# A decoder layer with routed experts: token rows scattered to regions per expert inside the decoder loop

## The diff under test

Each expert gets a region of its own in the list, wide enough for all tokens. A row's place is then known once the tiles before it have been counted, so ranks, positions and scatters move into the decoder loop, which gets a fifth lag. GpSimd issues the four scatters of a tile behind the reciprocal roots and the bias addition of the step. Behind the loop each region's tail is padded by 16 scatters of zeros, and a table gives each expert tile its first row. The loop body holds four steps in place of two; the shared expert's hidden width is cut into three pieces in place of four; the zero fills shrink to four.

```diff
@@ loop @@
-        HEAD_STEPS, LAST = 6, TILES + 4
-        LOOP_END = 30
+        HEAD_STEPS, LAST = 2 * RING, TILES + 5
+        LOOP_END = TILES - RING
...
@@ SyncE: zero fills, expert rows @@
-                if live(i, 0):
-                    if i == 0:
-                        sp.wait_ge(S["zero_ready"], 1)
-                    sp.dma_start(fill[:, bass.ds(t.n * ZERO_COLS, ZERO_COLS)], zeros[:]).then_inc(S["zero_in"], 16)
+                if i is not None and HEAD_STEPS - N_FILLS <= i < HEAD_STEPS:
+                    at = (i - HEAD_STEPS + N_FILLS) * ZERO_COLS
+                    sp.wait_ge(S["zero_ready"], 1)
+                    sp.dma_start(fill[:, at:at + ZERO_COLS], zeros[:]).then_inc(S["zero_in"], 16)
...
-                    free(sp, sent[k], t * (16 * TOPK))
...
-                sp.dma_start(row_in[:, k], sorted_dram[bass.ds(n * P, P), :]).then_inc(ex_row_loaded[k], 16)
+                start = nc.sync.value_load(row_start[0:1, bass.ds(n, 1)], min_val=0, max_val=EMPTY_AT + EMPTY_ROWS - P)
+                sp.dma_start(row_in[:, k], sorted_dram[bass.ds(start, P), :]).then_inc(row_loaded[k], 16)
...
@@ TensorE @@
+            def ranks(t):
+
+                pe.wait_ge(S["seen_ready"], t.n + 1)
+                free(pe, S["exp_route"], t.n + 1)
+                at = slice(EXPERTS, 2 * EXPERTS)
+                mm(ps_c[:, at], before[:], member[:, t.slot], start=True, stop=False)
+                mm(ps_c[:, at], ones_b[:], seen[:, t.slot], start=False, stop=True).then_inc(S["rank_mm"], 1)
...
+                if live(i, 4):
+                    alone(pe, S["x2_t_sb"], d.n + 1, S["pe_waited"])
+                if live(i, 5):
+                    ranks(e)
...
-            pe.wait_ge(S["onehot_ready"], 2)
-            for bank, left in ((ps_b, ones_b), (ps_a, before)):
-                for k in range(TOPK):
-                    last = mm(bank[:], left[:], onehot[:, :, k], start=(k == 0), stop=(k == TOPK - 1))
...
-                    for j in range(4):
-                        last = mm(ps_a[:, 0:DIM], hidden_t[:, (c - 1) % 2, j], ws2[:, j], start=(j == 0), stop=(j == 3))
+                    for j in range(3):
+                        k = min(P, SHARED - j * P)
+                        last = mm(ps_a[:, 0:DIM], hidden_t[0:k, (c - 1) % 2, j], ws2[0:k, j], start=(j == 0), stop=(j == 2))
...
-            pe.wait_ge(S["pos_ready"], 1)
             for i in range(RING):
+                if i == 1:
+                    entries_to_rows()
                 shared_step(0, i, i)
...
@@ GpSimd @@
+            def scatter(t):
+                alone(pool, S["pos_ready"], t.n + 1, S["pool_waited"])
+                alone(pool, S["routed"], t.n + 1, S["pool_waited"])
+                for j in range(TOPK):
+                    g.indirect_dma_start(out=sorted_dram, out_offset=bass.IndirectOffsetOnAxis(ap=pos[:, t.ring, j:j + 1], axis=0),
+                                         in_=x2[:, t.ring], in_offset=None).then_inc(sent[t.ring], 16)
...
                     g.tensor_tensor(x1_bp[:, a_.slot], x1[:], bp_bc[:], ALU.add).then_inc(S["x1bp_ready"], 1)
+                if live(i, 5):
+                    scatter(e)
                 if live(i, 4):
-                    pool.wait_ge(S["topidx_ready"], d.n + 1)
-                    g.tensor_copy(chosen[:, bass.ds(d.n, 1), TOPK:2 * TOPK].rearrange("p a k -> p (a k)"), top[:, 0:TOPK])
-                    g.tensor_copy(chosen[:, bass.ds(d.n, 1), 0:TOPK].rearrange("p a k -> p (a k)"), top_idx[:, 0:TOPK])\
+                    alone(pool, S["topidx_ready"], d.n + 1, S["pool_waited"])
+                    g.tensor_copy(x2[:, d.ring, DIM:DIM + TOPK], top_idx[:, 0:TOPK])
+                    g.tensor_copy(x2[:, d.ring, DIM + TOPK:DIM + 2 * TOPK], top[:, 0:TOPK])
+                    g.tensor_copy(x2[:, d.ring, DIM + 2 * TOPK:], token_row[:, bass.ds(d.n, 1), :].rearrange("p a k -> p (a k)"))\
                         .then_inc(S["routed"], 1)
...
+            for e in range(EXPERTS):
+                g.indirect_dma_start(out=sorted_dram, out_offset=bass.IndirectOffsetOnAxis(ap=tail[:, e:e + 1], axis=0),
+                                     in_=zeros[:, 0:ROW], in_offset=None).then_inc(S["tails_in"], 16)
...
@@ VectorE, end of the router's chain @@
+                v.tensor_tensor(onehot[:, t.slot], top_idx[:, 0:TOPK].unsqueeze(2).broadcast_to(wide),
+                                iota_e[:].unsqueeze(1).broadcast_to(wide), ALU.is_equal).then_inc(step, 1)
+                yield
+                dve.wait_ge(step, at + 13)
...
+                    v.tensor_reduce(member[:, t.slot], onehot[:, t.slot].rearrange("p k e -> p e k"), axis=X, op=ALU.add)\
+                        .then_inc(step, 1)
+                yield
+                dve.wait_ge(step, at + 14)
+                v.tensor_tensor(seen[:, 1 - t.slot], seen[:, t.slot], member[:, t.slot], ALU.add).then_inc(S["seen_ready"], 1)
+                yield
+
+            def positions(t, i):
...
+                dve.wait_ge(S["rank_mm"], n)
+                v.tensor_tensor(row_of[:], ps_c[:, EXPERTS:2 * EXPERTS], region[:, 0], ALU.add).then_inc(S["rank_read"], 1)
+                yield
...
+                v.tensor_tensor(row_at[:], onehot[:, t.slot], row_of[:].unsqueeze(1).broadcast_to(wide), ALU.mult)\
+                    .then_inc(step, 1)
+                yield
+                dve.wait_ge(step, at + 1)
+                v.tensor_reduce(pos_f[:], row_at[:], axis=X, op=ALU.add).then_inc(step, 1)
+                yield
+                dve.wait_ge(step, at + 2)
+                free(dve, sent[t.ring], t.lap * (16 * TOPK))
+                v.tensor_copy(pos[:, t.ring], pos_f[:]).then_inc(S["pos_ready"], 1)
+                yield
...
-                those((cross_query, b, 2), (router_max, d, 4))
+                those((cross_query, b, 2), (lambda t: positions(t, i), e, 5), (router_max, d, 4))
```

More of the change, by code:

```diff
@@ L50 @@
 SUMS = 2
-ZERO_COLS = 1197
+REGION = TOKENS + P
+EMPTY_ROWS = EXPERTS * P
+EMPTY_AT = EXPERTS * REGION
+ZERO_COLS = 1064
 SUM_ZERO_COLS = 1056
@@ L62, with __init__ @@
 class Tile:
[L65 to L69, removed]
+    def __init__(self, lap, c):
+        self.quad, self.c = lap, c
+        self.n = lap * RING + c
+        self.slot, self.turn = c % 2, lap * 2 + c // 2
+        self.ring, self.lap = c % RING, lap + c // RING
     def later(self, k):
-        return Tile(self.pair, self.c + k)
+        return Tile(self.quad, self.c + k)
 def free(eng, sem, count):
@@ L111, in decoder @@
         iota_e = sb("iota_e", [P, EXPERTS])
-        iota_i = sb("iota_i", [P, PAIR_TILES], I32)
-        iota_t = sb("iota_t", [P, PAIR_TILES])
+        iota_i = sb("iota_i", [P, EXPERTS], I32)
+        tile_i = sb("tile_i", [P, 2], I32)
+        tile_of = sb("tile_of", [P, 2])
+        region_i = sb("region_i", [P, 2, EXPERTS], I32)
+        region = sb("region", [P, 2, EXPERTS])
         neg_half = sb("neg_half", [P, 1])
@@ L211, in decoder @@
         top_idx = sb("top_idx", [P, 8], U32)
-        chosen = sb("chosen", [P, TILES, META])
+        token_row = sb("token_row", [P, TILES, 2])
         token_row_i = sb("token_row_i", [P, TILES, 2], I32)
-        onehot = sb("onehot", [P, TILES, TOPK, EXPERTS], BF16)
+        onehot = sb("onehot", [P, 2, TOPK, EXPERTS], BF16)
+        member = sb("member", [P, 2, EXPERTS], BF16)
+        seen = sb("seen", [P, 2, EXPERTS], BF16)
+        row_of = sb("row_of", [P, EXPERTS])
+        row_at = sb("row_at", [P, TOPK, EXPERTS])
+        pos_f = sb("pos_f", [P, TOPK])
+        pos = sb("pos", [P, RING, TOPK], U32)
         ntile = sb("ntile", [P, EXPERTS])
@@ L219, in decoder @@
         tile_end = sb("tile_end", [P, EXPERTS])
-        tile_base = sb("tile_base", [P, EXPERTS])
-        pos_f = sb("pos_f", [P, TILES * TOPK])
-        pos = sb("pos", [P, TILES, TOPK], U32)
+        skip = sb("skip", [P, EXPERTS])
+        tail_f = sb("tail_f", [P, EXPERTS])
+        tail = sb("tail", [P, EXPERTS], U32)
+        passed = sb("passed", [P, 2, EXPERTS])
+        skipped = sb("skipped", [P, 2, EXPERTS])
+        entry = sb("entry", [P, 2, 2])
+        first_row = sb("first_row", [P, 2])
         eid_f = sb("eid_f", [P, PAIR_TILES])
+        eid = sb("eid", [1, PAIR_TILES], I32)
+        row_start = sb("row_start", [1, PAIR_TILES], I32)
         hit = sb("hit", [P, TOPK])
@@ L248, in decoder @@
         bias_part = prod[0:1, 0, 0:3 * BIASES // 2].bitcast(BF16).rearrange("p (k n) -> p k n", k=3)
[L249 to L254, removed]
+        entry_wide = c_prob[:, 0:4 * P].rearrange("p (w c n) -> p w c n", w=2, c=2)
         row_in = k_blk[:, 1].rearrange("p k h m -> p (k h m)")[:, 0:RING * ROW].rearrange("p (s d) -> p s d", d=ROW)
@@ L258, in decoder @@
         up_silu = flat_k[:, 2 * DIM:2 * DIM + 2 * SHARED].rearrange("p (s w) -> p s w", s=2)
-        hidden = flat_k[:, 2 * DIM + 2 * SHARED:2 * DIM + 4 * SHARED].rearrange("p (s w) -> p s w", s=2)
```

(135 more changed lines are left out.)

110 lines of the change are left out of this document (49 added, 61 removed).

## What the kernel has to compute

```python
x = layernorm(x + self_attention(x))            # per token, 16 heads of 16
x = layernorm(x + cross_attention(x, ctx))      # int8-like rounding of inputs and weights, 16 heads
x = layernorm(x + moe(x))

def moe(x):                                     # 4096 tokens of 256
    scores = softmax(x @ Wg.T)                  # 16 experts in 4 groups
    # the two groups with the largest maxima stay, of them the 4 largest experts
    y = sum over the 4 chosen: score * (silu(x @ W1[e].T) * (x @ W3[e].T)) @ W2[e].T     # width 176
    z = (silu(x @ Ws1.T) * (x @ Ws3.T)) @ Ws2.T                                          # width 352
    return y + z
```

## Baseline

| | |
|---|---|
| time, median of 3 runs | 1249.68 us |
| the profiled execution, its span | 1251.27 us, 1249.5 us |
| mean granted TensorE clock | 0.903 |
| busy: TensorE, VectorE, ScalarE, GpSimd | 79%, 63%, 37%, 54% |
| 160 to 600 us (loop): TensorE, VectorE, GpSimd busy | 343.74, 359.84, 210.72 us of 440 |
| 630 to 826 us (shared pass): the same | 157.25, 54.40, 133.55 us of 196 |
| 826 to 1204 us (expert pass): the same | 367.19, 217.43, 223.23 us of 378 |

### One profiled run, no edit

The page is one execution under the profiler, slowest core; times in us unless marked ns, Lnnn a source line. Parts: engine busy times, 40 slices in busy tenths (PEclk is TensorE's granted clock), DMA queues, the critical chain, the costliest instruction groups (busy, mean ns, idle before and its releaser), DMA issues.

```text
span 1249.5 us, 25132 instructions
## 1 busy us (share of the span) xinstructions
PE 986.0 (79%) x6234; PEld 716.1 (57%) x6265; DVE 783.2 (63%) x2586; ACT 460.8 (37%) x1219; POOL 672.9 (54%) x824
## 2 busy tenths in 40 slices
PE   4687677788777787777398888859999999999930
PEld 2455455566555565555265555637777777776720
DVE  4678678888888888887642222226556556555544
ACT  1365365555555555554121111112222222222214
POOL 4544435554445554541166666646666666655644
PEclk9788788988888988886689999979999999999975
DMA  3155511222111222132023343336666666666667
GB/s 102 65 164 186 144 68 45 73 73 73 69 58 55 73 73 73 69 150 79 26 99 136 136 137 131 124 94 106 106 105 106 105 106 106 106 106 100 108 165 268
DMA packets 95166, 130.15 MB, mean 104 GB/s; under 512 B 11370, under 2 KB 81261, under 8 KB 94790
## 3 DMA queue, kind: packets, MB, share of 16 engines
q1 hardware_dynamic: 66958, 89.25, 22.6%
q0 software_dynamic: 26880, 36.32, 17.1%
q10 hardware_dynamic: 1296, 4.19, 0.8%
HBM read 56.76 MB, written 72.96 MB: 104 GB/s over the span
## 4 chain that ended last, share of the span: by engine, by line
PE 42%; DVE 21%; issue 15%; POOL 12%; DMA 6%; ACT 3%; POOLq 0%; DVEq 0%; SPq 0%; ACTq 0%
PE ps_a L703 9%; POOL sorted_rows L982 8%; PE ps_qkv L694 6%; PE ps_score L694 6%; DVE ps_qkv L1126 6%; PE ps_a L606 5%; PE ps_c L572 4%; PE ps_kv L630 3%; PE ps_c L638 2%; DMA xt_in<-in_x_t 2%; DMA sum_rows<-prod,sum_row 2%; DMA out_rows<-k_blk 2%; POOL rstd L928 1%; PE ps_a L566 1%; PE ps_qkv L473 1%
## 5 line engine op out<-in xcount | busy, mean ns | idle before, releaser
L1003 POOL DMA_INDIRECT sum_rows<-prod,sum_row x144 | 223.2, 1550 | 154.1 <-DVE sum_row L1400 106.5
L939 POOL TENSOR_TENSOR prod<-qk 128x256 f32<-128x256 f32 (+3 forms) x128 | 192.4, 1538 | 24.0 <-ACT qk L729 21.7
L982 POOL DMA_INDIRECT sorted_rows<-k_blk,pos_in x128 | 123.8, 967 | 60.9 <-issue 32.1
L729 ACT ACTIVATE k_blk<-ps_kv 128x256 f32<-128x256 f32 x176 | 67.6, 384 | 221.3 <-PE ps_kv L630 221.2
L703 PE MATMUL ps_a<-w,c_prob_t 88*128 x576 | 148.3, 379 | 0.7 <-DVE c_prob_t L1385 0.7
L926 POOL TENSOR_TENSOR veps<-mv,eps 128x1 f32<-128x1 f32 x64 | 12.1, 189 | 241.1 <-DVE mv L1172 221.4
L703 PEld LDWEIGHTS ps_a<-w,c_prob_t 88*128 88x128 f32 x576 | 109.1, 190 | 39.3 <-issue 10.2
L1385 DVE COPY c_prob_t<-ps_c 88x256 f32<-88x256 f32 (+1 forms) x176 | 81.7, 464 | 45.8 <-PE ps_c L638 40.8
L630 PE MATMUL ps_kv<-ident,k_blk 128*128 128x128 f32 x352 | 71.3, 284 | 49.5 <-DMA k_blk<-x_rows 25.9
L1126 DVE TENSOR_REDUCE ps_qkv<-prod 128x16 f32<-128x256 f32 (+3 forms) x128 | 98.7, 817 | 14.6 <-POOL prod L939 11.3
L694 PE MATMUL ps_qkv<-w,k_blk 128*128 x288 | 98.5, 465 | 0.0
(11 more groups left out here) (211 smaller groups left out, 2147.5 us busy)
## 6 DMA issues: line engine op xcount, KB each, us to landing
sorted_rows<-zeros SPq DMA_DIRECT2D x32, 598.5 KB, 3.1
k_blk<-sorted_rows SPq DMA_DIRECT2D x144, 133.0 KB, 2.2
w<-in_w SPq DMA_DIRECT2D x3, 2816.0 KB
w<-sum_rows SPq DMA_DIRECT2D x14, 512.0 KB, 5.5
sum_rows<-zeros SPq DMA_DIRECT2D x8, 528.0 KB, 4.6
xt_in<-in_x_t SPq DMA_DIRECT2D x32, 128.0 KB, 2.4
ctx_in<-in_ctx_t SPq DMA_DIRECT2D x32, 128.0 KB, 2.4
x_in<-in_x SPq DMA_DIRECT2D x32, 128.0 KB, 2.1
```

Of the source, the lines that this page charges most:

```text
L939: last = g.tensor_tensor(products(t, r), q[:, 4 * r:4 * r + 4].unsqueeze(2).broadcast_to(shape), k[:, 0:m].unsqueeze(1).broadcast_to(shape ...
L982: g.indirect_dma_start(out=sorted_dram, out_offset=bass.IndirectOffsetOnAxis(ap=pos_in[:, k, j:j + 1], axis=0), in_=row_in[:, k], in_offse ...
L1003: g.indirect_dma_start(out=sum_dram[c % SUMS], out_offset=bass.IndirectOffsetOnAxis(ap=sum_row[:, k:k + 1], axis=0), in_=down[:, k], in_of ...
```

## Expected

VectorE's in-order list was taken to pace the decoder loop, row scatters the shared pass. Loop +60 us, shared pass −50 and some 10 earlier, zero fills −7, longer body −2: sum −9, 1241 us; range 1216 to 1268 us.

## On the chip

Change in run time: +4.7%.

The changed kernel takes 1307.66 us (median of 4 runs, 1306.19 to 1308.96) against 1249.56 us before: a ratio of 1.0469, 95% interval 1.0444 to 1.0493. It is slower, where faster was forecast. The profiled execution has a span of 1307.1 us and a mean granted clock of 0.842 (before 0.903).

What follows compares the result with a forecast made beforehand.

Steps and rivals of the forecast that it cites:

- GpSimd has room for the scatters in the loop: Decoder loop: GpSimd can take the scatters, some 5.1 us beside the 6.49 us it waits for VectorE in a step.
- the seven new VectorE operations: Decoder loop: two groups of added VectorE operations cost 0.95 to 1 us each, 1.95 us in a step, +60 us.
- The strongest way to the other side: Decoder loop: VectorE's seven operations cost 2.5 us in a step through waits, +78 us, 1259 us; chance of slower overall 0.32.
- the longer loop body: Decoder loop: a body of four steps in place of two changes the time by −2 us.
- fewer zero fills: Queue ahead of the input load that stalls the loop for 21.79 us: fewer fills there give −7 us.
- the shared pass: Behind the loop: a tile takes about 4.4 in place of 5.95 us, −50 us over 32 tiles; start some 10 us earlier.

## Review

### Why the prediction was wrong

The main cause: four scatters ahead of GpSimd's attention products (6.0 us in a step) push these products some 3.5 us later (they start 4.5 to 4.9 us behind the router's `MAX8` in place of 1.1 to 1.3), onto VectorE operations that can't run beside them and stand until they end. In the changed kernel three VectorE operations lost 74 us over the loop in that way: the rounding of the cross-attention's output 43.5 us (1861 in place of 412 ns on average), the multiplication by the row numbers that give each chosen row its place 17.1 us, the cast of these positions 13.4 us. With the scatters behind the products and the row numbers and position sums in PSUM all three waits were gone and the kernel took 1245.4 us in place of 1307.7 us. With the scatters left ahead and the operands in PSUM (and a rounding 257 columns wide, which waited like that of 256) it took 1290.5 us, and with the scatters behind and the operands in SBUF 1283.2 us. Against the kernel without waits, the three operations then take 76.5 us longer in the changed kernel, 48.2 and 34.1 us longer in these two, and the kernels take 62.3, 45.1 and 37.8 us longer: the time goes with the waits. With the scatters ahead, PSUM operands and the rounding on ScalarE the kernel took 1294.3 us, and the next product of two SBUF tensors waited instead (60.5 in place of 11.6 us): it is no matter of one operation.

The Trainium skill, page "SBUF — State Buffer", section "Who interferes with whom", has the rule: VectorE and GpSimd share one pair of SBUF ports, which VectorE needs for copies, casts and scalar operations in their two-port form, and for two SBUF inputs beside a GpSimd instruction that reads SBUF; the later of the two is blocked. The traces agree with it: held were a scalar operation (up to 2.9 us), a cast and two products of SBUF tensors, while reductions and operations with a PSUM operand kept their durations. The page "VectorE: DVE Perf Modes" of the Trainium skill, section "Mode 2×_2P", allows that form for an odd width that is the same in source and destination. The trace agrees here too: with 257 columns the rounding waited as with 256 (57.4 and 55.8 us).

Step by step:

- That GpSimd has room for the scatters in the loop: right as a sum of busy time and wrong as a conclusion. It counted how long GpSimd idles in a step (6.49 us before) and not where its other work would move. This is the step that failed. The idle stretch lay behind the products; the change puts the scatters ahead of them. Waits of VectorE for the products stood at nothing in the sum and measured 74 us.
- That the seven new VectorE operations, which count the choices and work out the places of the rows, cost 1.95 us in a step, +60 us: about right by itself. With the waits taken away a step takes 19.6 us on average, 18.8 us without the stall at the turn of the loop, against 17.07 us before: 1.8 us more. The seven take 1.4 us of that themselves. In the changed kernel a step takes 22.2 us with the stall.
- The strongest way to the other side was put at 1259 us, by waits of half a microsecond in a step for GpSimd or for the rank product, with which TensorE counts the rows ahead of a tile. The waits for the rank product were 3.7 us over the whole loop. The waits for GpSimd came, at 2.4 us in a step, and not where VectorE waits for a result of GpSimd: none of the held operations reads what the products write.
- That the longer loop body gives 2 us: wrong in sign. VectorE stands still for 3.0 us at each of four turns of the loop, 12.1 us in all, where the kernel before loses 0.3 us at each of eleven, 3.3 us. The kernel before with four steps in a body has no such stall and took 0.27% longer; so something else of the change, alone or with the longer body, brings it. What, stays open. One trace of it may be the DMA queue that the page of the profile calls `q14 instruction`: 43 packets in the changed kernel, 17 before, 22 before with four steps in a body. That this is the stall is not shown.
- That fewer zero fills shorten the stall on the input load by 7 us: did not happen, 22.32 in place of 21.79 us, though 4 fills stand in place of 32. What the load waits for stays open.
- That the shared pass takes 4.4 us for a tile and starts 10 us earlier relative to the loop, −60 us: right, and a little more than forecast. A tile takes 4.21 us in place of 5.93 (the forecast has 5.95), and from its first product to the expert pass it is 148 in place of 203 us, −55 us. The pass starts 2.8 us behind the last choice of experts in place of 14.0 us, −11 us more.

The sum shows the same. With the waits away the kernel lies at 1245.4 us, 4 us from the 1241 us forecast, and the waits account for the difference of 62 us. That the rest comes so near is in part luck: the loop without waits costs 61 us more than before, where the forecast's terms make 51 us, and what follows it saves 67 us, where they make 60 us.

TensorE's clock is no rival for the main part. Between 200 and 560 us TensorE waits 86.5 us for the attention output in the changed kernel, 50.9 us before, and its mean granted clock there is 0.75, between its two levels of 1.2 and 2.4 GHz, against 0.90; the transposes of that output take 447 in place of 300 ns each. But with the scatters behind the products the clock was still 0.80 and the transposes took 403 ns, and the kernel was as fast as before. How much of the 62 us the step from 0.80 to 0.75 makes is not shown.

### What to carry to other kernels

Before work is put into an engine's idle time, look which of its instructions move, and what runs on the other engines at their new place: between GpSimd and VectorE that means the operations of VectorE with two SBUF inputs, and its SBUF to SBUF casts and scalar operations. Such a wait hides inside the duration of an operation, so compare the mean duration of each shape before and after; the view of waits stays silent. Move the blocker, or give every operation in its reach an operand in PSUM (shown here for a product and a cast); freeing one operation hands the wait to the next.

The sign stood already in the trace of the kernel before: two roundings of the same shape from the same line, one beside an addition of GpSimd, one in the pipeline's last steps, where GpSimd idles.

```profile
410.55 0.73 POOL L959 TENSOR_TENSOR x_bp<-x,bp_bc 128x256 f32<-128x256 f32 x1
...
410.75 0.67 DVE L1121 TENSOR_SCALAR x_round<-x,x_inv 128x256 f32<-128x256 f32 x1
...
600.35 0.35 DVE L1121 TENSOR_SCALAR o_round<-mix,o_inv 128x256 f32<-128x256 f32 x1
```

The first takes 0.67 us in place of 0.35 and ends 0.14 us behind the addition. No run moved that addition, so this one is read and not tested; but a shape with two durations in one trace is the place to ask what another engine does beside it.

### What the runs showed of the hardware

- A held VectorE operation is sometimes let in between two of GpSimd's queued products and sometimes not. With the scatters behind the products the cast of the positions ended with the third of four (1.41 us). In the changed kernel's steps behind a turn of the loop the multiplication by the row numbers stood for 4.18 us until the last had ended. What decides it is open.
- The rounding ran beside GpSimd's scatters in 0.35 us: GpSimd's instructions for an indirect DMA did not hold it, where products did.
- The stall of 3.0 us at the turn of the loop is there in the changed kernel and in every variant of it (2.8 to 3.6 us), and not in the kernel before with a body of as many steps (0.3 us).
